# Macaron block on eight cores: other places for output stores, input loads, slab reloads and head norms

**Profiler page.** One profiled execution on the slowest core, in us unless ns is written; L12 is line 12 of the kernel. 1 busy time (PEld: TensorE's weight loads), 2 busy tenths in 40 slices (PEclk: granted clock), 3 DMA queues, 4 the chain that ended last, 5 costly groups with the idle time before them and its releaser, 6 DMA issues.

```text
span 2752.7 us, 41765 instructions; the slowest of 8 cores (2736.1 to 2752.7 us)
## 1 busy us (share of the span) xinstructions
PE 2585.8 (94%) x12280; PEld 1152.7 (42%) x12528; DVE 1600.2 (58%) x2194; ACT 1202.3 (44%) x1967; POOL 618.9 (22%) x507
## 2 busy tenths in 40 slices
PE   4999999999998899999989999999999989999999
PEld 1444444444443344444434444444444433444444
DVE  5666434857666766633466664266666767666313
ACT  3334334457676233433522433344667742243332
POOL 0143152200001114325231351431000020236113
PEclk9999999999999999999999999999999999999999
DMA  6795231201001268652296742212100104676223
GB/s 189 224 270 162 92 108 62 47 16 32 16 13 35 70 211 247 198 177 93 77 255 229 241 152 87 92 51 43 32 17 17 39 9 138 199 255 200 82 92 108
DMA packets 58068, 321.73 MB, mean 117 GB/s; under 512 B 6528, under 2 KB 6656, under 8 KB 25088
## 3 DMA queue, kind: packets, MB, share of 16 engines
q1 hardware_dynamic: 43648, 281.29, 31.8%
q0 software_dynamic: 14208, 37.75, 6.6%
HBM read 251.92 MB, written 83.89 MB: 122 GB/s over the span
## 4 chain that ended last, share of the span: by engine, by line
PE 74%; DVE 14%; issue 7%; DMA 2%; ACT 2%; DVEq 0%; SPq 0%; ACTq 0%; POOL 0%; POOLq 0%
PE ps L549 29%; PE ps L575 17%; PE ps L638 7%; DVE wb L1033 5%; PE ps L681 4%; PE ps L634 4%; PE ps L695 4%; PE ps L605 2%; DVE wb L1065 2%; DMA xn<-wall 1%; PE ps L473 1%; PE ps L496 1%; PE ps L712 1%; DVE xn L995 1%; DVE R L1093 1%
## 5 line engine op out<-in xcount | busy, mean ns | idle before, releaser
L549 PE MATMUL ps<-xn,wb 128*128 128x512 bf16 x4011 | 922.2, 383 | 31.1 <-DVE wb L1033 10.1
L575 PE MATMUL ps<-arena,wb 128*128 128x512 bf16 x3513 | 788.1, 380 | 26.5 <-DVE R L1093 22.7
L549 PEld LDWEIGHTS ps<-xn,wb 128*128 128x128 bf16 x4096 | 402.5, 99 | 533.5 <-issue 69.8
L836 ACT ACTIVATE arena<-ps,small 128x512 bf16<-128x512 f32 x512 | 351.4, 687 | 546.7 <-PE ps L549 537.2
L575 PEld LDWEIGHTS ps<-arena,wb 128*128 128x128 bf16 x3584 | 350.0, 98 | 464.3 <-issue 55.1
L1033 DVE SCALAR_TENSOR_TENSOR wb<-ps,oddc,xn 128x512 bf16<-128x512 f32 x512 | 347.1, 743 | 217.4 <-PE ps L496 156.8
L1336 POOL TENSOR_TENSOR R<-R,pb 128x512 f32<-128x512 f32 x192 | 254.7, 1328 | 771.3 <-ACT pb L854 713.4
L932 ACT ACTIVATE pb<-ps,negm 128x512 bf16<-128x512 f32 (+3 forms) x640 | 369.3, 623 | 134.5 <-PE ps L681 94.0
L1076 DVE TENSOR_TENSOR arena<-arena 128x1024 bf16<-128x1024 bf16 x64 | 46.5, 726 | 414.5 <-ACT arena L836 414.5
L638 PE MATMUL ps<-xn,wb 128*128 128x512 bf16 x1000 | 247.6, 379 | 5.8 <-ACT arena L898 2.1
L1336 POOL TENSOR_TENSOR R<-R,arena 128x512 f32<-128x512 f32 x96 | 128.7, 1342 | 491.7 <-ACT arena L851 425.0
(11 more groups left out here) (100 smaller groups left out, 2125.1 us busy)
## 6 DMA issues: line engine op xcount, KB each, us to landing
xn<-wall SPq DMA_DIRECT2D x128, 1024.0 KB, 7.2
kept<-wb SPq DMA_DIRECT2D x64, 1024.0 KB, 9.8
wb<-kept SPq DMA_DIRECT2D x64, 1024.0 KB, 5.3
wb<-wall POOLq DMA_DIRECT2D x16, 1024.0 KB, 9.5
outT<-R POOLq DMA_DIRECT2D x24, 512.0 KB, 9.1
R<-xT SPq DMA_DIRECT2D x16, 512.0 KB, 11.3
R<-xT POOLq DMA_DIRECT2D x16, 512.0 KB, 13.6
outT<-R SPq DMA_DIRECT2D x16, 256.0 KB, 6.9
```

The costliest lines, as they stand in the source:

```text
L549: m = pe.matmul(ps[i][:, :], wt[:, cc * 512 + i * 128: cc * 512 + (i + 1) * 128], xsl(st, cc, t0 + nh * 512), start=(cc == 0), stop=(cc == ...
L575: m = pe.matmul(ps[b][:, :], wt[:, x % 2 * 512 + x // 2 * 128: x % 2 * 512 + x // 2 * 128 + 128], act_block(blk, x), start=(pos in (0, 1, ...
L836: act.activation(dst, ps[i][:, :], AF.Gelu, bias=b1c[:, hc:hc + 1]).then_inc(g["gelu"].sem, g["gelu"].up((f, ti, p, n, nh, i)))
```

**Timings so far.**

| | before |
|---|---|
| time, median of 3 | 2754.67 us |
| lowest, highest | 2751.99, 3156.23 us |
| the profiled execution | 2754.52 us |
| its span (slowest core) | 2752.7 us |
| spans of the 8 cores | 2736.1 to 2752.7 us |
| TensorE busy | 2585.8 us (94%) |
| VectorE, ScalarE, GpSimd busy | 58%, 44%, 22% |
| granted TensorE clock, by core | 0.988 to 0.994 |
| chain that ended last | TensorE 74%, VectorE 14%, issue 7%, DMA 2%, ScalarE 2% |
| DMA, mean over the span | 117 GB/s |

**Task.**

```python
def _layernorm(x, axis=-1, eps=1e-5):
    m = jnp.mean(x, axis=axis, keepdims=True)
    v = jnp.var(x, axis=axis, keepdims=True)
    return (x - m) / jnp.sqrt(v + eps)
...
    l2 = jnp.sqrt(jnp.sum(x * x, axis=-1, keepdims=True))
    xn = x / jnp.maximum(l2, 1e-12) * scale_norm * gamma
    qkv = jnp.einsum('bnc,fc->bnf', xn, w_qkv)
...
    q = q * scale_attn
    sim = jnp.einsum('bihd,bjhd->bhij', q, k)
    sim = jnp.where(causal_mask, neg, sim)
    attn = jax.nn.softmax(sim, axis=-1)
    out = jnp.einsum('bhij,bjhd->bihd', attn, v)
...
    lt = jax.lax.dynamic_slice_in_dim(x, LORA_TOKEN_INDEX, LORA_DIM, axis=1)
    even = lt[:, ::2, :]
    odd = lt[:, 1::2, :]
    m1 = (even[:, :4, :, None] * odd[:, :4, None, :]).reshape(Bx, Hx, Dx)
    m2 = (even[:, 4:, :, None] * odd[:, 4:, None, :]).reshape(Bx, Dx, Hx)
    h = jnp.einsum('bsd,hd->bsh', x, W1) + scale * jnp.einsum('bsd,bhd->bsh', x, m1) + b1
    h = jax.nn.gelu(h, approximate=False)
    out = jnp.einsum('bsh,oh->bso', h, W2) + scale * jnp.einsum('bsh,boh->bso', h, m2) + b2
...
    x = x + 0.5 * _L0_ffn_ref(_layernorm(x), ...)
    x = x + _L0_attn_ref(_layernorm(x), ...)
    x = x + 0.5 * _L0_ffn_ref(_layernorm(x), ...)
```

**Patch.** The first tile's output stores and the refills of that tile with the next sequence move into the second tile of f2 (p = 0); the second tile's refills move into f1 of the next sequence, behind its slab 2. Each kept slab's reload waits for its own store, and the first three for one more. The first half of slab 1 of f2 is loaded into a part of the exponentials' ring, once the last exponentials there are used. In the loop over j, VectorE does the residual adds ahead of the making of weights. Squares, norms and bounds of the heads are put later in attention's order.

```diff
@@ -157,6 +157,11 @@
 OPS = sum(HALVES[-1]) // 2
 
 
+NORM_AFTER = (3.5, 6, 7, 7, 7, 4.5, 5, 3.5)
+BOUND_AFTER = ((5.5, 7, 8.5), (10, 12, 13.5), (10.5, 12.5, 14), (10.5, 12.5, 14), (10.5, 12.5, 14), (7.5, 8.5, 9.5), (8, 9.5, 10.5),
+               (6, 7.5, 8.5))
+
+
 class Order:
 
 
@@ -170,7 +175,10 @@
 
         later = []
         for t, item in sorted(self.due, key=lambda d: d[0]):
-            if t <= self.now and not (self.open and item[0] in ("norm", "bound")):
+            held = self.open and item[0] in ("norm", "bound")
+            held |= item[0] in ("bound", "root", "shift") and any(
+                i[0] in ("norm", "bound", "root") and i[-1] == item[-1] for _, i in later)
+            if t <= self.now and not held:
                 self.items.append(item)
             else:
                 later.append((t, item))
@@ -194,16 +202,15 @@
         self.add(("op" if kind == "op" else "proj", kind, h, nb, half), 1.0)
         if half == 1 and kind in "qk":
             if h >= 2:
-                self.after((4.0, 2.5, 1.5, 1.5)[nb], ("sq", kind, h, nb))
+                self.after((6.0, 4.5, 3.0, 1.5)[nb], ("sq", kind, h, nb))
             elif nb == 3:
                 for i in range(4):
                     self.after(1.5, ("sq", kind, h, i))
             if nb == 3:
-                late = 1.5 if 2 <= h < 5 else 0
-                self.after(3.5 + late, ("norm", kind, h))
+                self.after(NORM_AFTER[h], ("norm", kind, h))
                 if kind == "k":
-                    for t, what in ((5.5, "bound"), (7, "root"), (8.5, "shift")):
-                        self.after(t + 2 * late, (what, h))
+                    for t, what in zip(BOUND_AFTER[h], ("bound", "root", "shift")):
+                        self.after(t, (what, h))
 
 
 def attn_order():
@@ -245,6 +252,8 @@
     assert not later and not ops and not scored
     o.now += 100
     o.settle()
+    for h in range(HEADS):
+        assert o.items.index(("root", h)) < [i[:4] for i in o.items].index(("s", h, 0, 0))
     return o.items
 
 
@@ -306,6 +315,7 @@
         gamc = small[:, SM_GAM:SM_GAM + CC]
         scol = small[:, SM_SCALE:SM_SCALE + 1]
         F = [xn[:, 8192 + 4096 * i: 12288 + 4096 * i].bitcast(F32) for i in range(2)]
+        F_ahead = pb[:, 2048:6144].bitcast(F32)
         nsq = [t[:, 256 * i: 256 * (i + 1)].bitcast(BF16) for t in (tC, rstd) for i in range(2)]
         hi, lo = sqt[:, 0:512], sqt[:, 512:1024]
         evt = [pb[:, 1024 * i: 1024 * (i + 1)].bitcast(F32) for i in range(4)]
@@ -336,6 +346,14 @@
 
             c0 = 28672 + ((s % 2) * 2 + a) * 512
             return arena[:, c0:c0 + w]
+
+        def f32_half(feed, half):
+
+            return F_ahead if feed[1:] == ("f2", 1) and half == 0 else F[half]
+
+        def f32_landed(feed, half):
+
+            return g["fa" if feed[1:] == ("f2", 1) and half == 0 else f"fl{half}"]
 
         def quarter(slot, u):
 
@@ -1024,14 +1042,15 @@
                     over = {1: 8 * p - 1, 3: 8 * p, 4: 8 * p + 1, 5: 8 * p + 3}.get(n, -1)
                     if over >= 0:
                         stored(dve, feed, over)
-                dve.wait_ge(g[f"fl{half}"].sem, g[f"fl{half}"].at(feed))
+                landed = f32_landed(feed, half)
+                dve.wait_ge(landed.sem, landed.at(feed))
                 odd = odd_at(st, seq)
                 wt = wb[slot_of(st, seq, RAW_POS[n])]
                 for k in range(4):
                     cc = 4 * half + k if n < 4 else 4 * p + k
                     c0 = (4 * half + k) * 512
                     i = dve.scalar_tensor_tensor(wt[:, c0:c0 + 512], ps[4][:, :], odd[:, n * 8 + cc: n * 8 + cc + 1],
-                                                 F[half][:, k * 512:(k + 1) * 512], ALU.mult, ALU.add)
+                                                 f32_half(feed, half)[:, k * 512:(k + 1) * 512], ALU.mult, ALU.add)
                 i.then_inc(g["wbt"].sem, g["wbt"].up((feed, half)))
 
             def make_slab(feed):
@@ -1140,14 +1159,14 @@
                             todo = list(apply[j])
                             if j > 0:
                                 weight_sum(f, ti, p, 4 + j, "S4")
+                            if j > 0:
+                                residual_add(f, ti, p, j - 1, 5)
+                                if p == 0:
+                                    residual_add(f, ti, p, j - 1, 6)
                             if new and j < 3:
                                 make(feed[5 + j], 0)
                             if new and j == 3 and p == 0:
                                 make(feed[8], 0)
-                            if j > 0:
-                                residual_add(f, ti, p, j - 1, 5)
-                                if p == 0:
-                                    residual_add(f, ti, p, j - 1, 6)
                             for k, c in todo[:2]:
                                 ln_one(*k, c)
                             if j == 3 and a and a[0] == "f1" and a[2] == 0:
@@ -1365,9 +1384,16 @@
                     norms = next_norms(st, seq, ti)
                     for p in range(2):
                         a, b = norms if norms is not None and p == 1 else (None, None)
-                        if st == "f2" and ti == 1 and p == 0 and seq + 1 < BPC:
-                            refill(seq, 0, 6)
-                            refill(seq, 0, 7)
+                        if st == "f2" and ti == 1 and p == 0:
+                            for oc in range(CC):
+                                store(seq, 0, oc)
+                            if seq + 1 < BPC:
+                                for oc in range(CC):
+                                    refill(seq, 0, oc)
+                        if st == "f1" and seq > 0 and ti == 0 and p == 0:
+                            pool.wait_ge(g["wbt"].sem, g["wbt"].at(((seq, "f1", 2), 1)))
+                            for oc in range(CC):
+                                refill(seq - 1, 1, oc)
                         if a:
                             for n in (a, b):
                                 for j in range(7):
@@ -1387,15 +1413,9 @@
                                 ln_scale(*n, c)
                             if a and a[0] == "at" and j == 2:
                                 attn_weights(seq, 0)
-                            if st == "f2" and p == 1 and (seq + 1 < BPC or ti == 0):
+                            if st == "f2" and ti == 1 and p == 1 and seq + 1 < BPC:
                                 store(seq, ti, 2 * j)
                                 store(seq, ti, 2 * j + 1)
-                                if seq + 1 < BPC and j > 0:
-                                    refill(seq, ti, 2 * j - 2)
-                                    refill(seq, ti, 2 * j - 1)
-                if st == "f2" and seq + 1 < BPC:
-                    refill(seq, 1, 6)
-                    refill(seq, 1, 7)
 
             pool.memset(lt[:, :], 0.0).then_inc(g["zero"].sem, g["zero"].up(0))
             for seq in range(BPC):
@@ -1436,9 +1456,10 @@
                 p, n = divmod(idx, 8)
                 sig, key = released(st, seq, 1, p, n)
                 sp.wait_ge(g[sig].sem, g[sig].at(key))
-                if idx == 0:
-                    for i in range(12, 16):
-                        stored(sp, (seq, st, i), i)
+                stored(sp, (seq, st, idx), idx)
+                if idx < 3:
+                    over = (13, 15, 14)[idx]
+                    stored(sp, (seq, st, over), over)
                 slot = slot_of(st, seq, RAW_POS[n])
                 ld = g[f"rl{slot}"]
                 sp.dma_start(wb[slot][:, :], kept[2 * seq + (st == "f2")][idx]).then_inc(ld.sem, ld.up((seq, st, idx)))
@@ -1454,12 +1475,16 @@
                     s = g["xs2"]
                     sp.dma_start(rsl(k - 2, NT, NT), xT[0][k - 2][:, NT:S]).then_inc(s.sem, s.up(k - 2))
                 for half in range(2):
-                    if k > 0:
-                        sp.wait_ge(g["wbt"].sem, g["wbt"].at((FEED[k - 1], half)))
+                    if (st, idx, half) == ("f2", 1, 0):
+                        sp.wait_ge(g["pv_mm"].sem, g["pv_mm"].at((seq, LAST_G[31])))
+                        sp.wait_ge(g["rs_mm"].sem, g["rs_mm"].at((seq, 31, 1)))
+                    elif k > 0:
+                        user = FEED[k - 2] if (st, idx, half) == ("f2", 2, 0) else FEED[k - 1]
+                        sp.wait_ge(g["wbt"].sem, g["wbt"].at((user, half)))
                     if st == "f2" and idx == 0:
                         sp.wait_ge(g["proj_mm"].sem, g["proj_mm"].at((seq,) + LAST_PROJ))
-                    ld = g[f"fl{half}"]
-                    sp.dma_start(F[half][:, :], wall[dram_slab(idx)][:, half * 2048:(half + 1) * 2048]).then_inc(
+                    ld = f32_landed(feed, half)
+                    sp.dma_start(f32_half(feed, half)[:, :], wall[dram_slab(idx)][:, half * 2048:(half + 1) * 2048]).then_inc(
                         ld.sem, ld.up(feed))
                 if idx > 0:
```

(2 more changed lines are left out.)

**Predicted.** TensorE, busy 94% of the span, was taken to bound the kernel. Gains of 6, 10, 4, 11 and 6 us sum to 37 us, less some 7 us, for 2725 us, range 2704 to 2749 us.

**Outcome.** The edit saved 1.2% of the run time.

| | before | after |
|---|---|---|
| time, median | 2754.7 us | 2722.7 us |
| ratio after / before, 95% interval | | 0.9883, 0.986 to 0.9905 |
| profiled execution, its span | 2754.52, 2752.7 us | 2722.11, 2720.3 us |
| spans of the 8 cores | 2736.1 to 2752.7 us | 2710.8 to 2720.3 us |

The kernel is 32 us faster, 1.2%. In the table of parts further down, the last two columns are taken from cores 4 to 7 alone, since in those two profiled executions cores 0 to 3 ran at a lower granted clock (0.934 to 0.980) than cores 4 to 7 (0.982 to 0.994).

The account below looks back on a forecast made before the run.

Parts of the forecast that it names:

- residual adds ahead of the making of weights: In first tiles, while weights are made, the earlier add frees the bank sooner: 6 of 22.7 us behind residual adds.
- Later head norms: In attention, later places should give back 11 of the 22.9 us behind squares and maxima of the head norms.
- slow case: Late slabs at each boundary and later norms holding up exponentials at each head eat the gains: 2765 us.
- Reload of a kept slab: At the first sequence's last stage, going to its second tile: store leaves the chain, about 6 of 6.5 us back.
- Second sequence's start: The second tile's refill leaves this point, where 9.8 us are lost on even rows: 10 us, part of it clock.
- Half slab loaded ahead: Loading half a slab ahead is worth some 2 us at each of two starts: 4 us.
- 7 us taken off for stores meeting reloads and refills meeting slabs: First output stores meet reloads at the second tile's start, the refill meets the next first tile's slabs: some 7 us off.

**Why the total was right and most of its terms were not.**

The forecast was 2725 us, within 2704 to 2749, and "within 2%" as the likeliest case; 2722.7 us was measured, 0.9883 of before. That the total came out is luck: the terms it was added up from were mostly wrong, and their errors cancelled. The main cause is the order of the residual adds, which the forecast had as one of its smaller terms.

- **Main cause: residual adds ahead of the making of weights, forecast 6 us.** With this reordering alone the kernel took 2734.0 us against 2754.0 us, a ratio of 0.9917 (0.989 to 0.9944); with everything but this reordering it was 0.9993 (0.9968 to 1.0018), no gain that can be measured. So it is worth 20 to 23 us alone and about 30 us on top of the rest. VectorE ran the four operations that make half a slab (2.71 us) ahead of the add that empties a PSUM bank, and TensorE stood up to 2.5 us behind such adds, 26 times, 22.7 us in all; after it stands 4.9 us. The term was mis-sized. The forecast named the right mechanism and the right place, "only while weights are made, in first tiles", and then took a quarter of the row for it without asking how much of the row lies there. As the mean of the eight cores, 19.3 us of waits behind adds lay in first tiles, and all of them went.
- **Later head norms, forecast 11 us: nothing that can be measured.** With the old places put back into the changed kernel the time was 2722.55 and 2723.02 us, against 2722.7 us with the new ones. Of the 15.3 us of waits behind the squares 10.1 went and the 7.6 us behind the maxima stayed, but waits behind exponentials rose from 0.7 to 8.3 us and those behind the splitting of sums from 7.1 to 8.4 us. At one head the bound, put later, waits on VectorE behind a reciprocal of 3.35 us and holds up ScalarE's exponentials. Attention with f1's last part came to 1107.5 to 1108.0 us in four kernels with the new places against 1105.1 to 1105.8 us in three with the old; that difference goes with the granted clock and not with TensorE's waits, which were 54.6 us there before and 53.3 us after. The forecast had the held-up exponentials among its dangers, but put them into its slow case alone: the sum has half of the 22.9 us as a gain and no price for what takes their place.
- **Reload of a kept slab, forecast 6 us from asking for each slab as its own store lands and from less traffic beside it.** The chain did go through one store and one reload, and that link is gone. But asking singly was not needed for that: with the first reload held for the stores of slabs 12 to 15 as before, and the first tile's stores and refills moved, the kernel took 2723.8 us (0.9891) and the wait was 0.1 us. What had made it, as far as the landings show, was traffic: with the output stores behind them and the refills later, the reloads landed in 6.4 us, against 13.2 us in the kernel before and 12.0 us with new adds and norms and all transfers as before. What asking singly brings by itself was not run. Moreover the 6.5 us of the slowest core were not typical: two cores waited 6.5 and 5.9 us, the other six less than 1 us each.
- **What the forecast missed: GpSimd.** In the last part of f2's first tile the output stores stood between GpSimd's residual adds and the scaling of the next tile's norm. In sequence 0 six of the eight cores waited 3.1 to 3.4 us for that scaling before the change; on the slowest core, whose waits the forecast read, the wait for a kept slab stood in its place. With early adds, later norms and all transfers as before, TensorE waited 2.5 us for it in sequence 1 on the slowest core. Moving the first tile's stores and refills on top of that shortened the first tiles by 8.6 us and took the time from 2734.4 us, a ratio of 0.9926 (0.99 to 0.9951), to 2723.8 us, 0.9891 (0.9867 to 0.9914). Of TensorE's waits in these last parts 4.3 us went behind the scaling, 1.6 us behind a kept slab and 1.5 us behind the weights. How much of the 4.3 us is GpSimd's own time for issuing stores and how much comes from freer DMA engines was not run apart; the trace shows 1.2 of 2.5 us for one pair of issues.
- **Why the two gains do not add.** Behind late adds all moved transfers together brought the first tiles 1.6 us only. In sequence 1 TensorE did not wait for the scaling at all in the kernel before; with early adds alone it waited 2.0 us, the mean of the cores, and with the stores moved too it no longer did. So there the early adds uncovered this wait. That this is the whole of the difference is not shown.
- **Second sequence's start, forecast 10 us from the moved refill.** The 9.8 us of waits for even rows, and the 94.70 of 105 us that TensorE was busy there, are the same loss, on the slowest core; the mean of the eight cores was 6.2 us, and 4.9 us of it are still there after. With the second tile's refills, the kept slabs' reloads and the half slab as before, the time was 2723.8 us, a ratio of 0.9891, and the first tiles took 923.4 us against 922.6: these three together bring nothing that can be measured (they were not run one by one). The first part of the second sequence fell from 117.8 to 113.0 us, but to 113.5 with this refill at its old place and to 113.7 with all transfers as before; 1.9 us of it are waits behind adds. What stays is VectorE's wait for the slabs, 22.2 us in the kernel before and 18.0 in the one after, as the two lines of VectorE's waits (us in total, times, longest) show:

```profile
DVE wb L1033 <- DMA xn<-wall: 22.2, 4, 12.6
```

```profile
DVE wb L1052 <- DMA xn<-wall: 18.0, 5, 10.7
```

- **Half slab loaded ahead, forecast 4 us: nothing that can be measured.** The first part of f2 is 115.1 and 115.2 us without it, 115.0 and 115.2 us with it.
- **7 us taken off for stores meeting reloads and refills meeting slabs: not needed.** The stores did not make the reloads late: the second tile of sequence 0's f2 starts with a part of 102.4 us, against 102.3 us in f1's second tiles. The refill did meet the slabs: four half slabs asked for behind it landed in 10.4 to 12.9 us on the slowest core, and the same four in 6.3 to 8.7 us on the slowest core of the kernel with the refill at its old place. But the part in which it now falls, the first of the second sequence, took 113.0 us against 113.5.

**What to carry to other kernels.**

Where an engine serves both TensorE's banks and the next weights, try putting the operation that frees a bank ahead of the one that fills a buffer needed later; here that alone was worth 0.8%, and 1.1% with the rest. Before a wait's row is put into a sum, split it by stretch and by core: four fifths of the waits behind residual adds lay where the change acted, and the wait for a kept slab lay on two of the eight cores. When operations are put later in one fixed order, price what waits at the new place: here the waits that left the squares came back, for the most part, behind the exponentials.

**What the runs showed of the hardware that was not expected.**

A pair of store issues of 512 KB took GpSimd 1.21 us of its own time, about one of its 128x512 adds (1.26 us). The reload of 1 MB landed in 6.4 us with the stores behind it, and in 13.2 us among stores and refills (medians of three). Two gains found in the same first tiles did not add: the order of the adds alone 20.4 us, everything else without it 1.6 us, the whole change 30.7 us.
